# A three-block network on one core: projection rounds, score tiles, sample banks and the Fourier block's forward half rearranged

## The chip, the cores and the metric

The program runs on one core of a Trainium2 chip, in float32. The metric is the device time of one execution in microseconds; where several executions stand beside each other, their median is given.

## The reference, cut to what matters

The input x is 4 images of 32 channels and 96 by 96 pixels. It goes through four residual blocks, each with a group norm of one channel per group ahead of it:

```python
x = x + _L0_conv_ref(_gn(x), ...)   # halo attention: 8x8 queries against 14x14 keys, 4 heads
x = x + _L1_conv_ref(_gn(x), ...)   # deformable 3x3 convolution with mask
x = x + _L2_conv_ref(_gn(x), ...)   # rfft2, two 16x16 corners of modes mixed by w1 and w2, irfft2; plus a Chebyshev-Fourier branch
x = x + _L3_conv_ref(_gn(x), ...)   # q, k, v by 1x1 and depthwise 3x3; irfft2(rfft2(q) * rfft2(k)) * v in 8x8 patches
```

In the attention block q, k and v come from one 1x1 convolution (w_qkv); sim = q . (k + rel), softmax over 196 keys, times v. In the Fourier block the norm is (x - mean) * rstd per channel of an image, and everything up to the mode mixing is linear in x.

## The kernel before

x_sb holds the whole x as 128 partitions (image, channel) by 9216 pixels. The four blocks run one after the other; each is a block of five instruction streams (SP, ACT, DVE, POOL, PE) that are written out by hand and joined by semaphores, and a new block begins when all streams of the last have ended.

**Projection** (stage_attention, first block, tiles ap_). PE multiplies the padded, normalised image xp by a block-diagonal weight wbd. A key matmul (L224) makes three padded rows, a query matmul (L229) four rows of queries, a value group (L249, `values`) four matmuls of 128 pixels into one bank of vps. DVE copies keys to kp (L193), ACT writes queries to a ring of two rows qrow (L204) and value groups to a ring of two rows vrow (L218), and SP stores both rings to DRAM (L174, L177). PE runs 12 rounds of two keys and two queries, then 5 rounds of two keys, then all 21 value groups.

**Attention** (second block, tiles at_). 144 windows of 8 by 8 queries; a PE loop of four windows. For a window, PE makes the scores of two pairs of images (L436, `scores(p)`): four matmuls of 32 rows by 128 columns, one for each of two images and two halves of the heads. DVE takes the maxima (L358), ACT exponentiates (L412), POOL scales (L340), PE transposes (L447), DVE and ACT evacuate the transposes (L368, L404), PE multiplies by the values (L459), and DVE adds to x_sb (L379). On DVE the maxima of pair 0, the residual and the evacuation stand in this order.

**Deformable convolution, near stage** (tiles dn_). 24 tiles of 4 rows, 8 steps of 12 columns each. In a step PE spreads weights (L1147, `spread(s + 1)`), DVE and ACT make the tent weights from it (`relu`, L1341, L1253), PE samples (L1161 and L1163, `sample(s)`, into the bank sps) and DVE keeps the samples (L1348, `keep(s)`). In the PE stream `sample(s)` waits for `keep(s - 1)`. Between spread and sample stands a filler: at k = 0 the turn of pixel rows (L1133), at k = 1 to 3 a third of the last tile's contraction (L1173, `contract`, bank ops), at k = 5 to 7 a third of the offset convolution (L1123, `conv`, bank cps) of the tile four ahead, at k = 4 nothing. The convolution waits for its slab of the image, a DMA. DVE adds the contraction to x_sb behind the keep of k = 4 (L1355, `residual`), and ACT evacuates the convolution (L1215).

**Fourier block, forward half** (stage_fourier, first block, tiles ff_ and fo_). DVE takes the statistics of x_sb (L1517), ACT the root (L1564); DVE normalises eight image rows at a time (L1536), PE turns them (L1586, `turn`), DVE copies the turned rows to xt (L1542), and PE transforms along the width (L1593, `along_width`), 12 groups. Then y is turned in ten quarters (L1615, DVE copies in L1559), and PE transforms along the height to z (L1620) and to the Chebyshev coefficients (L1627). A second block (fb_) mixes the modes and goes back; `stage_fftconv` (tiles fc_) is the last.

## Time and profile before

| | |
|---|---|
| runs of the kernel before | 1907.17, 1895.21, 1892.32 us; median 1895.21 |
| the profiled execution | 1907.17 us, span 1905.4 us |
| projection / attention / deformable near stage | 24 to 97.7 / 97.7 to 854.2 / 854.2 to 1357.5 us |
| Fourier forward half / the rest | 1367.1 to 1433.7 / 1433.7 to 1905.4 us |
| busy in the span | PE 87%, DVE 73%, ACT 62%, POOL 39% |

The stage borders are starts of a block's first instruction in the timeline. The profiled execution is the slowest of the three runs, 12 us above the median. Busy shares are averages over stages with different limits, so a change in one stage has to be read from the rows of that stage.

### The profile page before, as it was taken

Reading aid. Unit: us, or ns where it says so; the run is one execution under the profiler, and the core shown is the slowest. Engines: PE = TensorE matmul, PEld = TensorE weight load, DVE = VectorE, ACT = ScalarE, POOL = GpSimd, SP = SyncE. Lnnn points to the kernel's source line nnn. Section 1 sums busy time; section 2 is a strip of 40 time slices with the busy share of each in tenths; the row PEclk is TensorE's granted clock in tenths of the full one; section 3 lists DMA queues with packets and bytes.
Section 4 is the critical chain, followed back from the end, with each engine's and each line's share of the span. In section 5 each row is a group of like instructions: output and inputs, shape, how many; then the busy total and the mean of one; then the engine's idle time right before and its main releaser. Section 6 shows DMA issues by size and latency. Waiting matters only on the chain. (4 is left out here: it accounts for less than half of the span.)

```text
span 1905.4 us, 60932 instructions
## 1 busy us (share of the span) xinstructions
PE 1649.2 (87%) x22501; PEld 1149.3 (60%) x22501; DVE 1397.0 (73%) x2722; ACT 1172.2 (62%) x3699; POOL 743.5 (39%) x675
## 2 busy tenths in 40 slices
PE   4779999999999999983698888989398599999998
PEld 3556666666666666651355555555297277777776
DVE  5148888888888888883588787878652787777774
ACT  2358888888888888872677787877212234343432
POOL 0057887887887878861232333323100000000000
PEclk9959999999999999995799999999795799999999
DMA  4410100000000100005567666675240131322220
GB/s 165 145 36 25 28 25 27 24 28 27 25 28 23 29 23 28 25 15 155 160 192 198 177 190 189 187 191 141 47 70 2 46 73 45 79 52 72 55 69 18
DMA packets 163667, 149.33 MB, mean 78 GB/s; under 512 B 60030, under 2 KB 150887, under 8 KB 163383
## 3 DMA queue, kind: packets, MB, share of 16 engines
q1 hardware_dynamic: 163478, 146.72, 28.5%
q8 instruction: 130, 2.13, 0.5%
q14 instruction: 59, 0.48, 0.1%
HBM read 83.09 MB, written 45.89 MB: 68 GB/s over the span
## 5 line engine op out<-in xcount | busy, mean ns | idle before, releaser
L412 ACT ACTIVATE at_probs<-at_sc,at_nmx 128x196 f32<-128x196 f32 x1152 | 473.7, 424 | 119.5 <-DVE at_nmx L358 117.4
L340 POOL TENSOR_TENSOR at_probs<-at_probs,at_rs 128x784 f32<-128x784 f32 x288 | 430.5, 1495 | 160.1 <-DVE at_rs L363 160.0
L358 DVE TENSOR_REDUCE at_nmx<-at_sc 128x4 f32<-128x784 f32 x288 | 277.7, 964 | 128.1 <-PE at_sc L436 128.1
L447 PE MATMUL at_pt<-at_ident,at_probs 128*98 128x128 f32 x2304 | 314.7, 280 | 40.4 <-DVE at_pts L368 39.7
L447 PEld LDWEIGHTS at_pt<-at_ident,at_probs 128*98 128x98 f32 x2304 | 243.4, 129 | 142.6 <-POOL at_probs L340 78.0
L436 PE MATMUL at_sc<-at_kw,at_qw 32*128 32x196 f32 x2304 | 275.1, 358 | 12.0 <-POOL at_qw L329 8.0
L1253 ACT ACTIVATE dn_mix<-dn_mps 128x432 f32<-128x432 f32 x384 | 183.2, 532 | 99.1 <-PE dn_mps L1147 98.8
L412 ACT ACTIVATION_READ_ACCUMULATOR at_probs<-at_sc,at_nmx 128x1 f32 x1152 | 235.1, 204 | 0.0
L1341 DVE TENSOR_SCALAR dn_mix<-dn_mps 128x432 f32<-128x432 f32 x384 | 213.6, 598 | 19.2 <-PE dn_mps L1147 19.1
L436 PEld LDWEIGHTS at_sc<-at_kw,at_qw 32*128 32x128 f32 x2304 | 186.4, 189 | 66.0 <-issue 55.4
L2130 PEld LDWEIGHTS fc_qps<-fc_wk,fc_xs 99*128 99x128 f32 x1728 | 200.6, 194 | 31.1 <-issue 28.9
L2130 PE MATMUL fc_qps<-fc_wk,fc_xs 99*128 99x128 f32 x1728 | 214.1, 281 | 1.1 <-DMA fc_xs<-in_ones 1.1
L1161 PEld LDWEIGHTS dn_sps<-dn_mix,dn_patch 128*32 128x32 f32 x6144 | 145.1, 111 | 100.7 <-DVE dn_sampled L1348 57.7
L368 DVE COPY at_pts<-at_pt 98x512 f32<-98x512 f32 x288 | 196.2, 681 | 0.9 <-PE at_pt L447 0.8
L1161 PE MATMUL dn_sps<-dn_mix,dn_patch 128*32 128x96 f32 x6144 | 172.5, 250 | 27.9 <-issue 14.3
L379 DVE SCALAR_TENSOR_TENSOR x_sb<-at_ov,at_hm,x_sb 128x64 f32 (+1 forms) x576 | 163.5, 284 | 29.4 <-PE at_ov L459 4.4
L2058 DVE SCALAR_TENSOR_TENSOR fc_vsb<-fc_hv,fc_tap,fc_vsb 128x768 f32<-128x768 f32 x192 | 183.7, 1010 | 0.0
L404 ACT COPY at_pts<-at_pt 98x512 f32<-98x512 f32 x288 | 171.9, 597 | 6.5 <-PE at_pt L447 6.5
L1348 DVE COPY dn_sampled<-dn_sps 128x432 f32<-128x432 f32 x192 | 116.2, 605 | 74.8 <-PE dn_sps L1163 70.2
L459 PE MATMUL at_ov<-at_pts,at_vs 98*32 98x256 f32 x2304 | 156.8, 390 | 1.0 <-DVE at_pts L368 1.0
L2003 ACT COPY fc_qk<-fc_qps 128x512 f32<-128x512 f32 x72 | 42.2, 586 | 168.8 <-PE fc_qps L2130 168.8
L335 POOL TENSOR_TENSOR at_kw<-at_kp,at_relhw 128x196 f32<-128x196 f32 x144 | 86.4, 600 | 95.1 <-POOLq L156 95.1
(179 smaller groups left out, 2051.4 us busy)
## 6 DMA issues: line engine op xcount, KB each, us to landing
fc_xs<-fc_xp SPq DMA_DIRECT2D x144, 120.0 KB
dn_slab<-near_image SPq DMA_DIRECT2D x72, 200.0 KB, 4.2
at_vs<-attention_values SPq DMA_DIRECT2D x288, 49.0 KB
dn_offs<-near_maps SPq DMA_DIRECT2D x24, 486.0 KB
near_corners<-dn_split SPq DMA_DIRECT2D x24, 486.0 KB
dn_stack<-near_corners SPq DMA_DIRECT2D x48, 243.0 KB
dn_patch<-near_pixels SPq DMA_DIRECT2D x24, 384.0 KB
attention_values<-ap_vrow SPq DMA_DIRECT2D x21, 256.0 KB, 2.3
```

The costliest lines, as they stand in the source:

```text
L340: nc.gpsimd.tensor_tensor(probs[s][p][:, :, :, :], probs[s][p][:, :, :, :], rs[s][:, 2 * p:2 * p + 2, :].unsqueeze(3).broadcast_to([P, 2, ...
L358: nc.vector.tensor_reduce(nmx[s][:, 2 * p:2 * p + 2, :], sc[p][:, :, 0:2 * NK].rearrange("p b (j k) -> p b j k", j=2), AX.X, ALU.max, nega ...
L368: nc.vector.tensor_copy(pts[s][b][:, :, :, :], pt[b % 2][0:HK, :].rearrange("p (c j q) -> p c j q", c=2, j=2)).then_inc(even_ready, 1)
L404: nc.scalar.copy(pts[s][b][:, :, :, :], pt[b % 2][0:HK, :].rearrange("p (c j q) -> p c j q", c=2, j=2)).then_inc(odd_ready, 1)
L412: nc.scalar.activation(probs[s][p][:, b, j, :], sc[p][:, b, NK * j:NK * j + NK], ACT.Exp, bias=nmx[s][:, 2 * p + b, j:j + 1], accum_out=su ...
L436: mm = nc.tensor.matmul(sc[p][:, b, NK * j:NK * j + NK], qw[s][r, 2 * j:2 * j + 2, :], kw[s][r, :], start=True, stop=True)
L447: mm = nc.tensor.transpose(pt[b % 2][0:HK, o:o + P], probs[s][p][:, b % 2, j, HK * c:HK * c + HK], ident[:, :])
L1161: nc.tensor.matmul(sps[C * g:C * g + C, 2 * PX * b:2 * PX * b + 2 * PX], patch[t % 2][:, k, C * b:C * b + C], fours[:, :, g, :], start=Tru ...
L1253: nc.scalar.activation(mix[s % 2][b][:, :], mps[b][:, 0:COLS], ACT.Relu).then_inc(mix_act, 1)
L1341: nc.vector.tensor_scalar(mix[s % 2][b][:, :], mps[b][:, 0:COLS], 0.0, None, ALU.max).then_inc(mix_dve, 1)
L2058: mm = nc.vector.scalar_tensor_tensor(to, at, tap[:, t:t + 1], to, ALU.mult, ALU.add)
L2130: mm = nc.tensor.matmul(qps[m][:, P * b:P * b + P], rows(i, b, dy * W + P * j, P), wk[:, dy, :], start=(dy == 0), stop=(dy == 2))
```

## The change

Five parts are changed together.

- **Projection:** the loops are written out as 21 rounds. A round has two keys and two queries (as long as there are any) and one value group; ACT and SP follow the same rounds, with a semaphore of its own for each ring.
- **Scores:** each matmul of 128 columns becomes two of 64 (h), so a pair's scores take eight matmuls in place of four. The PE loop body of four windows grows by 32 matmuls.
- **Near stage:** sps becomes two banks, and `sample(s)` waits for `keep(s - 2)`. The contraction moves into the bank of the convolution (ops = cps). So `conv(j, 0)` waits, from j = 5, for the residual of the tile before (semaphore added), and `contract(t, 0)` for the evacuation of the convolution ahead (maps_ready).
- **Fourier forward half:** PE turns x_sb itself, un-normalised, with the identity that the attention block has loaded. The statistics are taken by DVE between its copies, and the norm is applied later: z is scaled by rstd in its ACT copy, the mean is taken out of z[0, 0, 0] and, by a row of constants (cft_ones), out of the coefficients flat. Copies of xt and yt are shared by DVE and ACT. The transforms along the width and the height go by two halves of 64 columns. SP loads fw, fh, ch and ones first.
- **Norms:** the semaphore var_ready is replaced by a count of step_done.

```diff
--- before.py
+++ after.py
...
+                for i in range(ROUNDS):
+                    if i < NROW:
+                        store_queries(i)
+                    if i < NVG:
+                        store_values(i)
...
-                def both(i):
-                    for s in range(2):
-                        key_rows(i, s)
-                        query_rows(i, s)
-                both(0)
-                with pe.Fori(1, NROW) as i:
-                    both(i)
-                with pe.Fori(NROW, KROWS // 2) as i:
-                    for s in range(2):
-                        key_rows(i, s)
-                pixels = xp[:, :, :].rearrange("p r c -> p (r c)")
-                for g in range(NVG):
...
+                for i in range(ROUNDS):
+                    for h in range(2):
+                        if i < KPAIRS:
+                            key_rows(2 * i + h)
+                        if i < NROW:
+                            query_rows(i, h)
+                    if i < NVG:
+                        values(i)
...
                     for j in range(2):
-                        for b in range(2):
-                            r = slice(C * (2 * p + b), C * (2 * p + b) + C)
-                            mm = nc.tensor.matmul(sc[p][:, b, NK * j:NK * j + NK], qw[s][r, 2 * j:2 * j + 2, :], kw[s][r, :],
-                                                  start=True, stop=True)
+                        for h in range(2):
+                            for b in range(2):
+                                r = slice(C * (2 * p + b), C * (2 * p + b) + C)
+                                mm = nc.tensor.matmul(sc[p][Q64 * h:Q64 * h + Q64, b, NK * j:NK * j + NK], qw[s][r, 2 * j + h, :], kw[s][r, :],
+                                                      start=True, stop=True)
...
-        sps = psum("sps", [P, 512])
-        ops = psum("ops", [P, 512])
+        sps = [psum(f"sps{i}", [P, 512]) for i in range(2)]
         cps = psum("cps", [P, 512])
+        ops = cps
...
                     if j >= 1:
                         pe.wait_ge(maps_ready, j)
+                    if j >= 5:
+                        pe.wait_ge(added, j - 4)
...
-                if s >= 1:
-                    pe.wait_ge(mix_dve, kept_count(s - 1))
+                if s >= 2:
+                    pe.wait_ge(mix_dve, kept_count(s - 2))
...
             def contract(t, k):
                 if k == 0:
                     pe.wait_ge(mix_dve, kept_count(DSTEPS * t + DSTEPS - 1))
+                    pe.wait_ge(maps_ready, min(t + 5, DTILES))
                     if t >= 1:
                         pe.wait_ge(added, t)
...
+                def keep(g):
+                    dve.wait_ge(turned, g + 1)
+                    if g >= 2:
+                        dve.wait_ge(y_done, g - 1)
+                    nc.vector.tensor_copy(xt[g % 2][:, 0:4, :].rearrange("p r n -> p (r n)"), tps[g % 2][0:W, 0, :]).then_inc(xt_dve, 1)
+                for g in range(G8):
+                    keep(g)
+                    for k in range(18 * g // G8, 18 * (g + 1) // G8):
+                        nc.vector.bn_stats(stats[:, k, :], x_sb[:, k * 512:(k + 1) * 512]).then_inc(step, 1)
...
+                dve.wait_ge(z_sb, 1)
+                nc.vector.tensor_tensor(z[:, 0, 0, 0:1], z[:, 0, 0, 0:1], back_shift[:, 1:2], ALU.add)
+                dve.wait_ge(z_done, 3)
+                nc.vector.scalar_tensor_tensor(flat[:, :], yps[0][:, 0:2 * M1 * M2], rstd, flat_shift[:, :], ALU.mult, ALU.add)
...
                     act.wait_ge(z_done, k + 1)
-                    nc.scalar.copy(z[:, :, 8 * k:8 * k + 8, :], zps[k][:, :].rearrange("p (y k r) -> p k y r", y=8, r=2)).then_inc(z_sb, 1)
-                act.wait_ge(z_done, 3)
-                nc.scalar.copy(flat[:, :, :, :], yps[0][:, 0:2 * M1 * M2].rearrange("p (b a r) -> p a b r", b=M2, r=2)).then_inc(z_sb, 1)
+                    nc.scalar.activation(z[:, :, 8 * k:8 * k + 8, :], zps[k][:, :].rearrange("p (y k r) -> p k y r", y=8, r=2),
+                                         ACT.Copy, scale=rstd).then_inc(z_sb, 1)
...
+                def turn(g):
+                    if g >= 2:
+                        pe.wait_ge(xt_dve, g - 1)
+                        pe.wait_ge(xt_act, g - 1)
+                    for r in range(LRows):
+                        o = (LRows * g + r) * W
+                        mm = nc.tensor.transpose(tps[g % 2][0:W, r // 4, P * (r % 4):P * (r % 4) + P], x_sb[:, o:o + W], ident[:, :])
+                    mm.then_inc(turned, 1)
+
+                def along_width(g):
+                    pe.wait_ge(xt_dve, g + 1)
+                    pe.wait_ge(xt_act, g + 1)
+                    if g >= 2:
+                        pe.wait_ge(y_sb, g - 1)
+                    for r in range(LRows):
+                        for i in range(2):
+                            n = slice(64 * i, 64 * i + 64)
+                            mm = nc.tensor.matmul(yps[g % 2][n, FW * r:FW * r + FW], xt[g % 2][:, r, n], fw[:, :], start=True, stop=True)
+                    mm.then_inc(y_done, 1)
...
+                turn(0)
+                turn(1)
                 pe.wait_ge(loaded_first, 64)
...
+                for g in range(G8):
+                    along_width(g)
+                    if g + 2 < G8:
+                        turn(g + 2)
...
                 for k in range(KY):
-                    pe.wait_ge(yt_sb, (2 * k + 1) // 4 + 1)
+                    yt_ready((2 * k + 1) // 4)
                     for part in range(2):
-                        mm = nc.tensor.matmul(zps[k // 8][:, 64 * (k % 8):64 * (k % 8) + 64], yt[:, 2 * k + part, :], fh[:, part, :],
-                                              start=(part == 0), stop=(part == 1))
+                        for i in range(2):
+                            n = slice(64 * i, 64 * i + 64)
+                            mm = nc.tensor.matmul(zps[k // 8][n, 64 * (k % 8):64 * (k % 8) + 64], yt[:, 2 * k + part, n], fh[:, part, :],
+                                                  start=(part == 0), stop=(part == 1))
...
```

On PE, the end of the projection's keys-only loop (ps is the bank of keys and queries, vps that of values) and the first value groups, before:

```order
L224 ISA [waits ap_keys_out]
L224 MATMUL ap_ps<-at_xp,at_wbd 128x306
L129 REGISTER_ALU
L224 ISA [waits ap_keys_out]
L224 MATMUL ap_ps<-at_xp,at_wbd 128x306
L240 REGISTER_ALU
L240 COMPARE_AND_BRANCH
L249 MATMUL ap_vps<-at_wbd,at_xp 128x128 x8
L249 MATMUL ap_vps<-at_wbd,at_xp 128x128 [waits ap_values_out]
L249 MATMUL ap_vps<-at_wbd,at_xp 128x128 x3
```

and the third round of the change:

```order
L226 MATMUL ap_ps<-at_xp,at_wbd 128x306 [waits ap_keys_out]
L232 MATMUL ap_ps<-at_xp,at_wbd 128x384 [waits ap_queries_out]
L226 MATMUL ap_ps<-at_xp,at_wbd 128x306 [waits ap_keys_out]
L232 MATMUL ap_ps<-at_xp,at_wbd 128x384 [waits ap_queries_out]
L240 MATMUL ap_vps<-at_wbd,at_xp 128x128 [waits ap_values_out]
L240 MATMUL ap_vps<-at_wbd,at_xp 128x128 x3
```

The value groups have moved from behind all keys to a place between them.

On PE, step k = 5 of the second tile in the near stage (mps is the bank of the spread, added counts residuals), before:

```order
L1147 MATMUL dn_mps<-dn_stack,dn_selw 128x432 [waits dn_mix_dve]
L1147 MATMUL dn_mps<-dn_stack,dn_selw 128x432 [waits dn_mix_act]
L1123 MATMUL dn_cps<-dn_slab,dn_wconv 32x384 [waits dn_maps_ready,dn_slab_in1]
L1123 MATMUL dn_cps<-dn_slab,dn_wconv 32x384 x3
L1161 MATMUL dn_sps<-dn_mix_0,dn_patch 32x96 [waits dn_mix_dve,dn_mix_act]
```

and in the change:

```order
L1148 MATMUL dn_mps<-dn_stack,dn_selw 128x432 [waits dn_mix_dve]
L1148 MATMUL dn_mps<-dn_stack,dn_selw 128x432 [waits dn_mix_act]
L1124 MATMUL dn_cps<-dn_slab,dn_wconv 32x384 [waits dn_added,dn_maps_ready,dn_slab_in1]
L1124 MATMUL dn_cps<-dn_slab,dn_wconv 32x384 x3
L1162 MATMUL dn_sps<-dn_mix_0,dn_patch 32x96 [waits dn_mix_dve,dn_mix_act]
```

The matmuls stand where they stood; the convolution has a further wait, and the sample behind it in the stream with it.

On DVE, the beginning of the Fourier block behind the statistics (ff_rows are normalised rows, ff_tps turned ones in PSUM), before:

```order
L1536 TENSOR_SCALAR ff_rows<-x_sb,ff_agg 128x768 [waits ff_step]
L1536 TENSOR_SCALAR ff_rows<-x_sb,ff_agg 128x768
L1542 COPY ff_xt<-ff_tps 96x1024 [waits ff_turned]
L1536 TENSOR_SCALAR ff_rows<-x_sb,ff_agg 128x768 [waits ff_turned]
L1542 COPY ff_xt<-ff_tps 96x1024 [waits ff_turned]
```

and from the first instruction on in the change:

```order
L1525 COPY ff_xt<-ff_tps 96x512 [waits ff_turned]
L1529 BN_STATS ff_stats<-x_sb 128x6
L1525 COPY ff_xt<-ff_tps 96x512 [waits ff_turned]
L1529 BN_STATS ff_stats<-x_sb 128x6 x2
L1525 COPY ff_xt<-ff_tps 96x512 [waits ff_y_done,ff_turned]
```

The normalising pass is gone, the copies are half as long, and the statistics stand between them.

## Rows read from the trace of the kernel before

**Rows 1.** Windows, projection: window; busy us of PE, PEld, DVE, ACT, POOL; clock; DMA; GB/s.

```profile
24.00:54.30 30.30, 30.26 (x95) 19.36 (x96) 11.71 (x25) 11.29 (x23) 0.00 (x0) 1.00 0.34 133
...
61.70:97.70 36.00, 21.61 (x170) 19.63 (x168) 0.95 (x2) 12.31 (x21) 0.00 (x0) 1.00 0.55 154
```

**Rows 2.** Waits, 24 to 97.6 us: total us, times, longest.

```profile
ACT ap_vrow L218 <- DMA attention_values<-ap_vrow: 18.9, 18, 2.3
```

**Rows 3.** Timeline, projection: start, us, engine, line, operation [idle before].

```profile
53.51 0.68 PE L224 MATMUL ap_ps<-at_xp,at_wbd 128*128 x2
...
54.68 1.19 PE L224 MATMUL ap_ps<-at_xp,at_wbd 128*128 x4
...
61.96 3.78 PE L249 MATMUL ap_vps<-at_wbd,at_xp 128*128 128x128 f32 x32
...
66.09 0.59 ACT L218 COPY ap_vrow<-ap_vps 128x512 f32<-128x512 f32 x1 [1.57 <-DMA attention_values<-ap_vrow]
...
94.03 0.59 ACT L218 COPY ap_vrow<-ap_vps 128x512 f32<-128x512 f32 x1 [0.30 <-DMA attention_values<-ap_vrow]
```

**Rows 4.** Tile of the scores, 200 to 800 us: min/median/max ns.

```profile
L436 PE MATMUL at_sc<-at_kw,at_qw x1888: 324/324/428, 201.7 to 799.7; 32*128 32x196 f32 x189
```

**Rows 5.** Tile of the last block’s forward transform, the same columns.

```profile
L2150 PE MATMUL fc_fps<-fc_qk,fc_dft x1152: 376/376/428, 1534.0 to 1897.1; 64*64 64x256 f32 x192
```

**Rows 6.** Timeline, one attention window.

```profile
504.11 0.93 PE L436 MATMUL at_sc<-at_kw,at_qw 32*128 32x196 f32 x8
...
507.38 0.68 DVE L368 COPY at_pts<-at_pt 98x512 f32<-98x512 f32 x1
...
508.21 1.05 PE L447 MATMUL at_pt<-at_ident,at_probs 128*98 128x128 f32 x8 [0.30 <-DVE at_pts L368]
...
509.19 0.60 PE L436 MATMUL at_sc<-at_kw,at_qw 32*128 32x196 f32 x4
```

**Rows 7.** Waits, deformable stage, 1000 to 1300 us (17 tiles).

```profile
PE dn_cps L1123 <- DMA dn_slab<-near_image: 8.1, 8, 1.6
...
PE dn_sps L1161 <- issue: 14.3, 10, 3.0
...
PE dn_sps L1161 <- DVE dn_sampled L1348: 6.3, 18, 0.4
```

**Rows 8.** Timeline, one tile, at the residual and the convolution.

```profile
1194.82 0.72 DVE L1355 TENSOR_TENSOR x_sb<-x_sb,dn_ops 128x384 f32<-128x384 f32 x1
...
1195.02 0.86 PE L1123 MATMUL dn_cps<-dn_slab,dn_wconv 96*32 96x384 f32 x8
...
1197.02 0.86 PE L1123 MATMUL dn_cps<-dn_slab,dn_wconv 96*32 96x384 f32 x8
```

**Rows 9.** Timeline, samples of the last tile.

```profile
1350.07 0.87 PE L1161 MATMUL dn_sps<-dn_mix,dn_patch 128*32 128x96 f32 x32 [0.25 <-DVE dn_sampled L1348]
...
1351.84 0.87 PE L1161 MATMUL dn_sps<-dn_mix,dn_patch 128*32 128x96 f32 x32 [0.81 <-DVE dn_sampled L1348]
```

**Rows 10.** Timeline, PE in the Fourier block’s forward half.

```profile
1380.87 3.57 PE L1586 MATMUL ff_tps<-fo_ident,ff_rows 128*96 128x128 f32 x16 [23.83 <-DVE ff_rows L1536]
...
1384.28 1.88 PE L1593 MATMUL ff_yps<-fo_fw,ff_xt 96*128 96x40 f32 x16
...
1386.88 1.88 PE L1593 MATMUL ff_yps<-fo_fw,ff_xt 96*128 96x40 f32 x16
...
1414.54 7.70 PE L1615 MATMUL ff_tps<-fo_ident,fo_y 128*96 128x128 f32 x40 [0.60 <-ACT fo_y L1568]
...
1422.08 7.78 PE L1620 MATMUL ff_zps<-fo_fh,fo_yt 96*128 96x64 f32 x64
...
1429.65 3.53 PE L1627 MATMUL ff_yps<-fo_ch,fo_yt 96*128 96x8 f32 x16
```

**Rows 11.** Timeline, last block, inverse transform in 64-column halves.

```profile
1602.18 0.69 PE L2164 MATMUL fc_ips<-fc_dft,fc_prod 128*64 128x64 f32 x16
```

**Rows 12.** Windows, Fourier, with the granted clock.

```profile
1381.00:1415.00 34.00, 33.40 (x292) 33.10 (x292) 20.75 (x23) 5.12 (x12) 0.00 (x0) 0.95 0.57 100
```

245 lines of the change are left out of this document (110 added, 135 removed).

## The prediction

> **What bounds the kernel now.** PE is busy 87% of the span, but the change touches four stages with different limits, so I read the stage borders first, then in each stage the windows, the waits of PE and of those it waits for, and the timeline of one repetition. In the projection the reader is to see that PE, dense in the first stretch (30.26 of 30.30 us), is busy only 21.61 of the last 36.00 us [rows 1]: the value copies wait 18.9 us for a ring row to be stored [rows 2]. In attention one window takes 509.19 - 504.11 = 5.08 us, and the transposes wait 0.30 us for an evacuation on DVE [rows 6]: a chain through PE and DVE, not one engine. In the near stage a step with a filler takes 1197.02 - 1195.02 = 2.00 us [rows 8], while samples that only wait for the single bank follow each other in 1351.84 - 1350.07 = 1.77 us [rows 9]. So the bank is the limit only where PE has no filler. In the Fourier block PE idles 23.83 us until the first normalised rows and then has no gap to speak of (33.40 of 34.00 us busy) [rows 10, 12].
>
> **Projection.** A key and a query together take 54.68 - 53.51 = 1.17 us, and the 32 records of four value groups 3.78 us, 0.945 a group [rows 3]. Twelve rounds with queries are now 12 x (2 x 1.17 + 0.945) = 39.4 us, plus the 30.3 - 24 x 1.17 = 2.2 us by which the first stretch is slower than its pace (the start). Five rounds of two keys and a group, a key at half of 1.17, are 5 x 2.11 = 10.6 us. From 24.0 this ends at 76.2. A round is longer than the 1.55 us that the stores need per group (nine pairs of copies between 66.09 and 94.03: 3.10 a pair [rows 3]), so the stores are hidden until there; the last four groups run at the stores' pace, and the last copy ends near 83.1, against 94.03 + 0.59 = 94.62 now: **-11.5**. Counting a key at its whole 0.68 us gives -9. The DMAs have room: 0.34 x 30.3 + 0.55 x 36.0 = 30 us of transfers [rows 1] in 59. SP now stores queries and values alternately; a value store can queue behind a query's, which the 2.1 to 3.3 us of a round cover, and not the last four. If those go at half the pace, it is -8; if the slow start is also filled, -14.
>
> **Scores.** The last scores matmul of a group lasts 428 ns where the others last 324 [rows 4]; I read the 104 ns as the part of a 128-column weight load that nothing covers. The nearest row with 64 columns and several tiles at once shows 428 against 376, so 52 ns [rows 5]. Of the 52 ns gained I give 12 back for eight matmuls where four stood: -0.04 us a group. Only the group of pair 0 is in the chain, as its maxima stand on DVE ahead of the residual and the evacuation that the transposes wait for; the group of pair 1 has the 0.30 us of idle PE [rows 6] as slack. 144 x 0.04 = **-5.8**. With both groups in the chain it is -12; if the long one is not the load, and the added matmuls cost 20 ns, +3.
>
> **Near stage.** The gain is bounded by what PE idled for a keep: 6.3 us in 17 tiles [rows 7], 8.9 in 24. Most steps have a filler and run at PE's 2.00 us, and there a free bank changes nothing; it works at k = 4 and in the last four tiles, which have no convolution. I take half, -4.8, since the tent weights can end the wait next. The new wait costs: the residual runs from 1194.82 for 0.72 us, to 1195.54, and the convolution behind it would start then and not at 1195.02 [rows 8]; with the semaphore, 0.58 us. Behind it in PE's stream are the sample of k = 5 and all that follows, so PE gets it back nowhere. It is covered in tiles whose slab is late: 8 of 17, by 1.0 us in the mean [rows 7]. It concerns 19 tiles: 19 x 9/17 x 0.58 = +5.8. The added wait of the contraction for the evacuated convolution I cost at nothing, because the whole step k = 0 lies between them. Sum **+1**; bounds -9 (no cost) and +11 (19 x 0.58, no cover, no gain).
>
> **Fourier forward half.** The turns no longer wait for statistics: the two first ones start with the block at 1367.1 and take the same 3.57 us [rows 10] at the low clock; with the last copy and the four first loads the width transform starts near 1371.3 and not at 1384.28: **-13**. The statistics move beside the loop, on DVE, which gives half of its copies to ACT and drops the normalising pass. DVE was busy 20.75 of 34.00 us [rows 12] with both; half of that and at most the 13 us of the old prologue make 23 us, which the loop just hides; without that cover it costs the difference. A group of the loop takes 2.60 us now (1386.88 - 1384.28) [rows 10]. In the last block 16 records of 64-column halves over all rows take 0.69 us, 43 ns each with the end of the last [rows 11]; the 32 records that a group now has are at most 1.38 us, and about 1.0 without that end counted twice, plus half of 3.57 halved again by the clock, 0.89, for the turn. I take 2.1 us, so 0.5 saved in each of 12 groups: **-6** (-3 to -7). The y turns (7.70 us) keep their transposes, 0. The height transform and the coefficients, 1433.18 - 1422.08 = 11.1 us now [rows 10], become 160 records at 29 to 43 ns, 4.7 to 6.9 us: **-5.9**. The root, its table load and the small operations of the norm stand beside this and the y turns; if they end last, it costs up to 3. The stage: **-24.9**, bounds -30 and -18. The rewritten norms cost nothing: one semaphore for another.
>
> The halves of a row use the same rows of the array, staggered in the trace [rows 11], and there they overlap. The Trainium skill ("TensorE: Matmul & The Clock Gate", Part 3, The mechanism) says that a weight load overlaps running matmuls only where the row group differs; by it the halves would gain nothing, 11.9 us less. The row disagrees, at 43 ns a record, but it stands in another stage.
>
> **Sum.** -11.5 - 5.8 + 1 - 24.9 = -41.2. The profiled execution would go from 1907.2 to 1866.0; it stands 12 us above the median 1895.2, so the forecast for the median is **1854**.
>
> **Rivals.** (a) The banks pay in full and the convolution's wait is hidden: near stage -9, 1844. For it: the slab is often the later [rows 7]. Against: residual and convolution collide in the tile shown [rows 8]. (b) The scores gain nothing or pay 3 us: 1863. For it: DVE and PE hand over to each other all along, and a wait taken out in one place can come up in the next. (c) The halves do not overlap (no gain along width and height): 1866; against it, [rows 11]. (d) In the Fourier loop the granted clock stays at the low level, 1.2 GHz. Before, it was 0.95 of full over a loop with PE busy 33.40 of 34.00 us [rows 12]; now PE pauses between turns and transforms. 16 small records took 3.53 us at the low clock where 16 others took 1.88 [rows 10], so a group goes from 2.1 to 4.0 us, 12 groups +23: 1877. Against it: the clock rose in the same place after the same 16 turns, and the pauses are short.
>
> (e) On the other side: the attention loop on PE, 33 passes of four windows, grows by 32 matmuls a pass and is fetched anew in each. What a fetch can cost stands in the near stage: PE waited 14.3 us in 10 places for nothing but its own instructions, the longest 3.0 [rows 7]. 33 x 3.0 = 99: 1953, slower than before from 41 / 33 = 1.25 us a pass on. Against it: a window now shows no such gap; its 5.08 us are filled by the chain [rows 6]. The Trainium skill ("Runtime: NRT & Kernel Launch", Instruction fetch mechanics) says that a taken branch out of the window of two pages forces a fetch, and that crossing a block in straight code is mostly hidden; the 14.3 us, in straight code, disagree with the second half, and no row before tells of the first.
>
> **How the numbers follow.** The forecast 0.58, (a) 0.14, (b) 0.12, (c) 0.04, (d) 0.05, (e) 0.03, anything else 0.04, spread about. One per cent is 19 us, about what a measurement of this kernel can tell from no change: faster means under 1876. Faster: 0.58 + 0.14 + 0.12 + 0.04, half of (d) and half of the rest, 0.92; within 1%: 0.05, the other halves; slower: (e), 0.03. The range goes from 1830, nearly all low bounds together, to 1878, (d) and all of the moderate high bounds; it leaves out (e) and mixtures, under 2 in 10.
>
> **What would show it.** Projection: value copies from the first rounds on, the last before 85 us, and few waits of ACT for attention_values. Scores: a last matmul nearer its median, and a window of 5.04 us. Near stage: PE waiting at the convolution for DVE's residual, about 0.5 us in half of the tiles, and no wait for keeps but at k = 4. Fourier: first width transform 4 us after the block's start, groups near 2.1 us. Wrong would be the whole if PE shows gaps at the loop's branch in attention, or if the clock falls in the Fourier loop.

## The result and the profile after

Over twelve runs each the median went from 1918.2 to 1845.1 us. Executions of one kernel differ here by up to 3%, in the profiles mostly by how long the granted clock stays low in the Fourier block, so the ratio, 0.9694 with a 95% interval from 0.9652 to 0.9736, compares only runs within 1.5% of the fastest of their kernel, seven of twelve before and all twelve of the change. A single profile against a single profile would mislead, and the table has two of the change.

The forecast was 1854 us, 41 us below 1895.2, the median of the three runs then shown. The time lies in the range, and the gain is larger than forecast: 50 to 66 us by the interval of the ratio. That 1854 stands only 9 us from 1845 is in part luck, as the three runs had a median 23 us below that of the twelve; from 1918.2 the same sum would have given 1877.

| stage, us | before | change | change, second profile | forecast of the step |
|---|---|---|---|---|
| projection | 73.7 | 59.5 | 60.2 | -11.5 |
| attention | 756.5 | 746.1 | 745.8 | -5.8 |
| near stage | 503.1 | 486.2 | 484.6 | +1 |
| Fourier forward half | 66.6 | 60.3 | 49.9 | -24.9 |
| Fourier back half | 61.6 | 56.0 | 54.8 | 0 |
| last block | 410.0 | 410.0 | 410.1 | 0 |
| whole span | 1905.4 | 1852.7 | 1839.4 | -41.2 |

**Projection.** In the change's waits of this stretch (total us, times, longest) the value copies wait for a store 3.7 us in 4 places, where it was 18.9 in 18 [rows 2]:

```profile
ACT ap_vrow L213 <- DMA attention_values<-ap_vrow: 3.7, 4, 1.4
```

Its timeline has the copies of two rounds without queries and the last copy (start, duration):

```profile
72.12 0.59 ACT L213 COPY ap_vrow<-ap_vps 128x512 f32<-128x512 f32 x1 [1.34 <-PE ap_vps L240]
...
74.05 0.59 ACT L213 COPY ap_vrow<-ap_vps 128x512 f32<-128x512 f32 x1 [1.34 <-PE ap_vps L240]
...
80.12 0.59 ACT L213 COPY ap_vrow<-ap_vps 128x512 f32<-128x512 f32 x1 [1.45 <-DMA attention_values<-ap_vrow]
```

A round without queries takes 74.05 - 72.12 = 1.93 us, not the 2.11 of the sum, and the last copy ends at 80.7 instead of 83.1. In [rows 3] it was 94.62.

**Scores.** The longest scores matmul of the change is 376 ns where it was 428 [rows 4]; the median is the same:

```profile
L436 PE MATMUL at_sc<-at_kw,at_qw x3668: 324/324/376, 199.7 to 779.9; 32*64 32x196 f32 x194
```

The 52 ns are what the sum took from [rows 5]. One window of the change, which answers to [rows 6]:

```profile
505.81 0.89 PE L436 MATMUL at_sc<-at_kw,at_qw 32*64 32x196 f32 x16
...
509.87 1.07 PE L447 MATMUL at_pt<-ident,at_probs 128*98 128x128 f32 x8 [0.21 <-DVE at_pts L367]
...
510.87 0.89 PE L436 MATMUL at_sc<-at_kw,at_qw 32*64 32x196 f32 x16
```

It is 510.87 - 505.81 = 5.06 us long where it was 5.08, and the sixteen records end 0.04 us after their start sooner (0.89, not 0.93). Half of that reaches the window.

**Near stage.** The waits of PE over the same 300 us as in [rows 7]:

```profile
PE dn_cps L1124 <- DMA dn_slab<-near_image: 7.9, 10, 1.6
...
PE dn_mps L1148 <- ACT dn_mix L1255: 3.0, 14, 0.2
PE dn_mps L1148 <- issue: 2.3, 1, 2.3
PE dn_cps L1124 <- DVE x_sb L1357: 1.7, 5, 0.3
PE dn_sps L1164 <- issue: 1.3, 1, 1.3
```

The wait of the samples for a keep (6.3 us) has no row any more. The convolution's wait for the residual is there, 1.7 us in 5 places, and the spread now waits 3.0 us for ACT's tent weights. And "issue", time for which the profile shows no reason but the supply of instructions, is 3.6 us where it was 14.3 ahead of the samples: nothing in the prediction had moved that. One place of the new wait, against [rows 8]:

```profile
1174.35 0.68 DVE L1357 TENSOR_TENSOR x_sb<-x_sb,dn_cps 128x384 f32<-128x384 f32 x1
1175.17 0.86 PE L1124 MATMUL dn_cps<-dn_slab,dn_wconv 96*32 96x384 f32 x8 [0.35 <-DVE x_sb L1357]
1177.18 0.86 PE L1124 MATMUL dn_cps<-dn_slab,dn_wconv 96*32 96x384 f32 x8
```

**Fourier forward half.** The first profile of the change, PE alone, against [rows 10]:

```profile
1326.27 3.62 PE L1594 MATMUL ff_tps<-ident,x_sb 128*96 128x128 f32 x16 [10.84 <-PEq L647]
...
1330.99 1.93 PE L1605 MATMUL ff_yps<-fo_fw,ff_xt 96*64 96x40 f32 x32 [1.10 <-DMA fo_ones<-in_cft_ones]
...
1334.73 1.94 PE L1605 MATMUL ff_yps<-fo_fw,ff_xt 96*64 96x40 f32 x32
...
1372.56 8.43 PE L1624 MATMUL ff_tps<-ident,fo_y 128*96 128x128 f32 x40 [0.53 <-ACT fo_y L1569]
...
1380.91 4.21 PE L1631 MATMUL ff_zps<-fo_fh,fo_yt 96*64 96x64 f32 x128
```

and the same profile's window over the loop, with the granted clock behind the busy times:

```profile
1331.00:1372.00 41.00, 41.00 (x464) 35.91 (x464) 16.65 (x27) 10.51 (x21) 2.16 (x1) 0.50 0.68 121
```

The turns begin with the block and the transforms 4.7 us later, as forecast; then a group takes 1334.73 - 1330.99 = 3.74 us where 2.1 was forecast, because the clock is at 0.50, the lower of its two levels (1.2 GHz), over the whole loop, with PE busy 41.00 of 41.00 us. That is rival (d). The second profile of the same kernel shows the other case:

```profile
1324.75 3.62 PE L1594 MATMUL ff_tps<-ident,x_sb 128*96 128x128 f32 x16 [10.42 <-PEq L647]
...
1328.48 1.26 PE L1605 MATMUL ff_yps<-fo_fw,ff_xt 96*64 96x40 f32 x32
...
1330.68 1.13 PE L1605 MATMUL ff_yps<-fo_fw,ff_xt 96*64 96x40 f32 x32
...
1332.75 1.13 PE L1605 MATMUL ff_yps<-fo_fw,ff_xt 96*64 96x40 f32 x32
...
1343.52 0.84 PE L1605 MATMUL ff_yps<-fo_fw,ff_xt 96*64 96x40 f32 x22 [1.94 <-issue]
...
1353.74 1.09 PE L1605 MATMUL ff_yps<-fo_fw,ff_xt 96*64 96x40 f32 x17 [3.65 <-issue]
```

```profile
1328.00:1350.00 22.00, 19.95 (x377) 17.37 (x376) 15.01 (x24) 9.52 (x19) 3.64 (x1) 0.98 0.96 172
1350.00:1361.00 11.00, 6.83 (x93) 6.09 (x90) 2.71 (x5) 1.98 (x5) 0.00 (x0) 0.62 0.63 116
```

At the upper level a group is 1332.75 - 1330.68 = 2.07 us, the forecast. But PE twice waits for its instructions, 1.94 and 3.65 us, and the clock falls in the second of these gaps.

### The profile page after: what moved, and what is told of

The parts are those of the page before. It is cut to its first block and busy times, and to the rows that moved or that the text cites. A ratio compares the mean times of both kernels' runs of the same rounds, so it can differ in the third digit from the quotient of the medians.

```text
span 1852.7 us, 65733 instructions
## 1 busy us (share of the span) xinstructions
PE 1638.9 (88%) x25077; PEld 1087.3 (59%) x25077; DVE 1392.6 (75%) x2710; ACT 1180.9 (64%) x3716; POOL 748.6 (40%) x675
## 5 line engine op out<-in xcount | busy, mean ns | idle before, releaser
L447 PE MATMUL at_pt<-ident,at_probs 128*98 128x128 f32 x2304 | 329.1, 280 | 31.9 <-DVE at_pts L367 29.4
L447 PEld LDWEIGHTS at_pt<-ident,at_probs 128*98 128x98 f32 x2304 | 230.0, 129 | 169.4 <-issue 80.6
L436 PE MATMUL at_sc<-at_kw,at_qw 32*64 32x196 f32 x4608 | 260.3, 342 | 11.8 <-POOL at_qw L328 7.7
L411 ACT ACTIVATION_READ_ACCUMULATOR at_probs<-at_sc,at_nmx 128x1 f32 x1152 | 254.7, 221 | 0.0
L436 PEld LDWEIGHTS at_sc<-at_kw,at_qw 32*64 32x64 f32 x4608 | 148.3, 133 | 73.7 <-issue 55.0
L403 ACT COPY at_pts<-at_pt 98x512 f32<-98x512 f32 x288 | 177.1, 615 | 4.3 <-PE at_pt L447 4.3
L1162 PE MATMUL dn_sps<-dn_mix,dn_patch 128*32 128x96 f32 x6144 | 167.1, 249 | 0.8 <-issue 0.5
L1148 PE MATMUL dn_mps<-dn_stack,dn_selw 42*128 42x432 f16 x768 | 120.9, 353 | 17.3 <-DMA dn_stack<-near_corners 5.0
```

The costliest lines, as they stand in the source:

```text
L403: nc.scalar.copy(pts[s][b][:, :, :, :], pt[b % 2][0:HK, :].rearrange("p (c j q) -> p c j q", c=2, j=2)).then_inc(odd_ready, 1)
L411: nc.scalar.activation(probs[s][p][:, b, j, :], sc[p][:, b, NK * j:NK * j + NK], ACT.Exp, bias=nmx[s][:, 2 * p + b, j:j + 1], accum_out=su ...
L436: mm = nc.tensor.matmul(sc[p][Q64 * h:Q64 * h + Q64, b, NK * j:NK * j + NK], qw[s][r, 2 * j + h, :], kw[s][r, :], start=True, stop=True)
L447: mm = nc.tensor.transpose(pt[b % 2][0:HK, o:o + P], probs[s][p][:, b % 2, j, HK * c:HK * c + HK], ident[:, :])
L1162: nc.tensor.matmul(sps[s % 2][C * g:C * g + C, 2 * PX * b:2 * PX * b + 2 * PX], patch[t % 2][:, k, C * b:C * b + C], fours[:, :, g, :], st ...
```

## The experiments

Stage times of every profile, in us. fw and bk are the Fourier block's forward and back half; low is the length of the stretch of low clock that reaches into the start of the forward half. It begins 6 to 10 us ahead of the block, in PE's idle time behind the near stage, so it is longer than the part that slows the block:

| kernel | proj. | attention | near | fw | bk | low |
|---|---|---|---|---|---|---|
| near_only | 73.6 | 748.8 | 496.3 | 69.9 | 56.7 | 23.9 |
| one_sample_bank | 74.1 | 752.2 | 503.4 | 96.7 | 60.8 | 88.7 |
| fourier_only | 73.2 | 756.5 | 496.5 | 49.9 | 62.0 | 10.2 |
| projection_only | 59.8 | 760.4 | 492.4 | 96.6 | 53.9 | 88.7 |
| scores_only | 73.9 | 748.1 | 498.7 | 67.2 | 61.2 | 23.9 |
| whole_width | 60.0 | 745.5 | 490.0 | 75.1 | 62.1 | 75.1 |
| rows_bank | 59.8 | 746.2 | 486.9 | 50.0 | 54.7 | 13.7 |
| dense_starts | 60.9 | 749.2 | 490.7 | 63.6 | 57.0 | 13.7 |
| rows_bank_again | 60.8 | 753.3 | 484.6 | 49.9 | 54.8 | 13.7 |
| late_weights | 59.7 | 746.1 | 484.0 | 54.6 | 53.4 | 10.2 |
| early_weights | 59.7 | 746.1 | 502.6 | 58.6 | 61.1 | 58.0 |

The kernel before has 23.9 us of low clock there, the first profile of the change 61.4, the second 13.7.

**near_only.** The kernel before with the near stage's lines of the diff above: sps as two banks, ops = cps and the two new waits.

> The kernel before with the near stage's part alone: two sample banks, contraction and map convolution in one. In the profiles the near stage went from 503 to 486 us. Theory 1: this comes from the second bank itself, because PE's instructions run further ahead of the engine when a sample need not wait for the last keep, so a gap in its instruction supply is covered; then the stage is 486 us here too, PE waits under 6 us before samples for nothing but its instructions (17 us before), and the kernel is 17 us faster. Theory 2: those gaps fall differently in every execution and the bank gives only the shorter step k = 3 and the last tiles, less the convolution's wait; then the stage is 497 to 503 us and the kernel within 6 us.

Ratio 0.9963 (0.9917 to 1.001), not told from no change. PE's waits in the same 300 us:

```profile
PE dn_cps L1125 <- DMA dn_slab<-near_image: 11.1, 9, 3.0
...
PE dn_cps L1125 <- DVE x_sb L1358: 2.4, 7, 0.4
PE dn_sps L1163 <- issue: 2.3, 2, 1.2
```

The wait for keeps is gone and that for instructions small, as by theory 1, but the stage is 496.3 us, near theory 2. The slab is late by 11.1 us here, and PE itself ran longer, as the waits of all profiles show below.

**one_sample_bank.** The kernel before with the bank shared and its waits, and one sample bank:

```diff
-        ops = psum("ops", [P, 512])
         cps = psum("cps", [P, 512])
+        ops = cps
...
+                    if j >= 5:
+                        pe.wait_ge(added, j - 4)
```

> The kernel before with contraction and map convolution in one bank and their new waits, but one sample bank as before: the cost of the new wait alone. By the prediction's sum, 19 tiles x 9/17 x 0.58 = 5.8 us longer, with the step of the convolution's first third 0.3 us longer in the mean. If the slab's lateness covers all of it, 0 to 2 us. Theory 1 on the second bank expects the instruction gaps before samples as in the kernel before, near 15 us.

Ratio 1.0002 (0.992 to 1.0085). PE's waits in 1000 to 1300 us, and the window over the unaltered Fourier block:

```profile
PE dn_cps L1125 <- DVE x_sb L1358: 6.8, 9, 0.9
PE dn_sps L1163 <- DVE dn_sampled L1351: 6.3, 18, 0.4
PE dn_sps L1163 <- issue: 5.1, 6, 1.8
```

```profile
1377.00:1445.00 68.00, 67.16 (x321) 64.12 (x322) 25.69 (x31) 5.12 (x12) 0.00 (x0) 0.51 0.30 51
```

The new wait is 6.8 us in 9 places, 0.76 each, so with one bank it is somewhat dearer than the sum had it (0.58 in 9 of 17); over the whole stage 8.5 us. The stage is no longer for it (503.4 against 503.1), while the time that PE waits for instructions is lower by as much (9.3 us against 17.5 between the first and the last keep). The Fourier block, whose code is that of the kernel before, ran 68 us at 0.51: a low clock over the whole loop needs no part of the change.

Waits of PE between the first and the last keep, from the profiles of this case:

| sample banks | for a keep, us | for instructions, us | first to last keep, us |
|---|---|---|---|
| one: before, one_sample_bank, fourier_only, projection_only, scores_only | 14.0, 14.6, 14.1, 15.5, 14.0 | 17.5, 9.3, 11.3, 6.0, 9.4 | 423, 425, 419, 412, 419 |
| two: near_only, change, whole_width, dense_starts, change_again, late_weights | 1.3, 2.0, 2.8, 1.2, 2.9, 1.3 | 3.3, 4.1, 5.2, 6.7, 1.1, 2.8 | 418, 406, 410, 409, 405, 405 |

Left out are rows_bank and rows_bank_again, which lack the convolution's wait, and early_weights, whose added loads run beside the last tiles (8.5 us for instructions, 421 from first to last keep).

The keep's wait falls by about 12 us in every profile. The instructions' wait falls from 10.7 to 3.9 us in the mean, with one overlap (6.0 and 6.7). The convolution's wait gives back 2.7 to 5.8, and the spread's wait for ACT's tent weights, at most 0.3 with one bank, 3.0 to 4.6; the slab is late by 11 to 12 with one bank and 8 to 15 with two. All of PE's waits in the stretch add up to 36 to 45 us with one bank and 25 to 31 with two, 12 less in the mean. The stretch is 11 us shorter in the mean (419.4 to 408.8).

The cleanest pair is near_only against one_sample_bank, which differ in the second bank alone: the waits add up to 30.5 and 44.9 us, the stretch to 418 and 425. Most of the other 8 us went into PE's own work, busy 385.9 us at a mean granted clock of 0.96 in near_only and 378.9 at 0.98 in one_sample_bank. So the shorter waits are the bank's; that the stretch itself shrinks by 11 us is seen only in kernels that have the other parts too.

**fourier_only.** The kernel before with the Fourier part (and the identity kept).

> The kernel before with the Fourier part alone. In the profile of the change the granted clock stayed at half from the start of this block to the y turns, and the forward half took 60 us where 42 were forecast. If the block's own work does that, the clock is 0.50 through the width loop here too, the forward half takes 60 us and the kernel is 6 to 12 us faster. If it hangs on what went before (the near stage's end 9 us earlier, another phase of the run), the loop may be at full clock, the forward half near 42 us and the kernel 25 us faster.

Ratio 0.9872 (0.9771 to 0.9973). Here the clock rose 3.6 us after the block's start, groups took 2.07 us, and the forward half 49.9, not 42. PE waited 1.19 and 3.41 us for instructions in the loop:

```profile
1376.07 0.79 PE L1602 MATMUL ff_yps<-fo_fw,ff_xt 96*64 96x40 f32 x21 [1.19 <-issue]
...
1386.01 0.67 PE L1602 MATMUL ff_yps<-fo_fw,ff_xt 96*64 96x40 f32 x16 [3.41 <-issue]
```

The clock fell 1.1 us behind the second gap, and the last groups and the first y turns ran at the low level. So 42 was out of reach also where the clock rose at once.

**whole_width.** The change, with one matmul in place of two halves in `along_width`:

```diff
-                        for i in range(2):
-                            n = slice(64 * i, 64 * i + 64)
-                            mm = nc.tensor.matmul(yps[g % 2][n, FW * r:FW * r + FW], xt[g % 2][:, r, n], fw[:, :], start=True, stop=True)
+                        mm = nc.tensor.matmul(yps[g % 2][:, FW * r:FW * r + FW], xt[g % 2][:, r, :], fw[:, :], start=True, stop=True)
```

> The changed kernel with the transform along the width by whole 128-column matmuls as in the kernel before, all else as in the change. Theory A: the halves are what keeps the granted clock low; then it rises within the first few groups as before, a group takes 2.6 us in place of 3.74 us, the loop 31 us in place of 41.6, and the kernel is 10 us below the change. Theory B: the un-normalised turns or the pauses at the start keep it low; then the loop is at half clock and a group takes near 1.94 + 3.5 = 5.4 us, some 20 us slower than the change.

The median of its four runs is 1865.2 us (1839.6 to 1889.1), ratio to the kernel before 0.9741 (0.9578 to 0.9903). The loop's window:

```profile
1334.00:1391.00 57.00, 56.81 (x272) 56.05 (x272) 17.47 (x28) 10.81 (x22) 2.97 (x1) 0.50 0.50 88
```

The clock is low without the halves too, so theory A falls; a group takes 4.99 us at the low level against 3.74 with halves, and at the upper level 2.60 [rows 10] against 2.07. The runs spread over 49 us, the change's over 22. The halves are worth most where the clock is low.

**projection_only** and **scores_only.** The kernel before with the rounds (and the norms' counts), and with the eight score matmuls.

> The kernel before with the projection's rounds alone (and the norms' semaphore). In the profiles the projection went from 73.7 to 59.5 us and attention from 756.5 to 746.1 us, most of the latter in its first twelve windows, at the low clock (72.3 to 63.9 us). Theory 1: the shorter stretch at the low clock in attention comes of the projection's new end; then both are seen here, 59.5 and 747 us, and the kernel is 23 us faster. Theory 2: it comes of the split scores; then the projection is 59.5 and attention stays at 752 to 757 us, 14 us faster.

> The kernel before with the split scores alone. Theory 1: windows at full clock go from 5.087 to 5.066 us as in the change's profile, 3 us in all, and the first twelve windows stay near 72 us; attention 753 us. Theory 2: the first twelve windows too are shorter, near 64 us, attention 746 us. The prediction's own -0.04 us a window would be 5.045 us.

The ratios are 0.9954 (0.9897 to 1.001) and 1.0214 (1.0032 to 1.0396). The one profile of scores_only carries no loss (its span is 1892.8 us), and its four runs reach from 1895 to 1938, so they prove little. The stages are clearer. The projection is 59.8 us with the rounds alone. The windows behind the first twelve take 664.8 to 665.0 us in all five kernels with the old scores and 661.3 to 663.0 with the new: -2 to -3.7 us. The first twelve windows take 72.3, 68.1, 64.8, 72.3 and 76.2 us in those five (before, one_sample_bank, near_only, fourier_only, projection_only) and 67.7, 63.9, 64.1, 64.1 and 67.7 with the new scores (scores_only, change, whole_width, rows_bank, dense_starts). They follow the stretch of low clock at the block's start, which the windows of near_only and projection_only show:

```profile
96.80:124.10 27.30, 19.55 (x106) 13.90 (x108) 11.28 (x22) 15.11 (x61) 14.71 (x17) 0.50 0.11 32
```

```profile
81.90:136.50 54.60, 45.72 (x250) 31.01 (x250) 24.77 (x52) 28.44 (x114) 27.05 (x28) 0.50 0.10 30
```

Both have the old scores, and the new rounds went with the longer stretch. So the 8.4 us that the change's first profile gained there are not shown to be the projection's doing; whether the new scores shorten the stretch (27 to 44 us against 27 to 55) stays open, as rows_bank_again, with the new scores, had 44 us of it and 72 us for the twelve windows.

**rows_bank** and **rows_bank_again.** The change with the contraction in the bank of the turned pixel rows:

```diff
-        ops = cps
         rps = psum("rps", [P, 512])
+        ops = rps
...
-                    if j >= 5:
-                        pe.wait_ge(added, j - 4)
...
-                    pe.wait_ge(maps_ready, min(t + 5, DTILES))
+                    pe.wait_ge(pixrow_ready, min(t + 6, DTILES))
```

> The changed kernel with the contraction in the bank of the turned pixel rows and not in that of the map convolution; so the convolution waits for no residual. The convolution waited 2.7 to 5.8 us for DVE's residual in three profiles with two sample banks. If that wait is paid, the stretch from first to last keep, 406 to 418 us, loses 3 to 6 us and the wait is 0. If the slab is the next to be late, its waits (8.6 to 15.2 us) grow by as much and nothing is gained. It also tests the second bank once more: waits of PE for nothing but its instructions under 6 us, for keeps under 3 us.

> The changed kernel with the contraction in the bank of the pixel rows once more, beside the change on the same chip. If the convolution's saved wait (2.7 to 5.8 us) were worth its size, its runs lie 3 to 6 us below the change's; if the slab is late instead, within 2 us of them. Near stage 484 to 491 us either way, PE's wait for keeps 1 to 3 us and for its instructions 2 to 7 us.

The convolution's wait for the residual is gone, and the slab is late instead:

```profile
PE dn_cps L1122 <- DMA dn_slab<-near_image: 10.0, 11, 2.3
```

The near stage is 486.9 and 484.6 us against 486.2 and 484.6, and the medians on the same chip are 1847.5 us (rows_bank_again) and 1848.0 (the change). The saved wait is worth nothing. The ratio to the kernel before is 0.9867 (0.9771 to 0.9963) for rows_bank and 0.9689 (0.9628 to 0.975) for rows_bank_again, the same kernel on two chips: the size of the gain hangs on how the kernel before ran beside it.

**dense_starts.** The change with matmuls whose results are overwritten:

```diff
+                for i in range(4):
+                    nc.tensor.matmul(zps[0][:, :], ident[:, :], x_sb[:, 512 * i:512 * i + 512], start=True, stop=True)
                 turn(0)
                 turn(1)
```

and two such in `ov[0]` ahead of attention's first scores.

> The changed kernel with matmuls added whose results are overwritten: two of 128 by 512 in PE's stream at the start of attention, where PE idles until 86.6 us, and four at the start of the Fourier block, ahead of the first turns (some 6.8 us at the low clock). Theory A: the granted clock rises sooner after dense matmuls, as it did in the projection (from 24.0 to 26.9 us); then the width loop runs at full clock, 25 us and not 41.6, the forward half takes 50 us and not 60.3, and attention's first twelve windows are below 63.9 us. Theory B: the clock comes back when it does, whatever PE runs; then the loop may be low as in the change, and the forward half is 6 us longer, 66 us.

```profile
1335.00:1350.70 15.70, 13.70 (x138) 9.11 (x138) 6.14 (x10) 4.85 (x8) 6.89 (x1) 0.83 0.73 135
1350.70:1384.20 33.50, 31.27 (x350) 27.24 (x350) 12.67 (x20) 8.07 (x16) 0.00 (x0) 0.50 0.52 91
```

The clock rose 5.5 us into the block, later than the 3.6 to 4.1 us of fourier_only, rows_bank, rows_bank_again and change_again, and fell again in a gap of 4.2 us for instructions, for the rest of the loop. The first twelve windows took 67.7 us, not under 63.9. So theory A has no support here. The runs have a median of 1867.5 us, 11 above rows_bank on the same chip, and a ratio to the kernel before of 0.9886 (0.9838 to 0.9935). The added work bought nothing.

**change_again.** The change for a second profile; it stands in the table above.

> The change unaltered, for a second profile. In the profiles so far the granted clock was low in the Fourier block's width loop for anything from 10 to 89 us, in unaltered code too. If that is chance of the execution, this profile may show another length than the 61.4 us of the first, and the forward half anything from 50 to 60 us, with projection 59.5 to 60 us and the last block 410.0 us as always. If it is a property of the change, the forward half is 60 us again.

Ratio to the kernel before 0.9716 (0.9629 to 0.9804). The forward half is 49.9 us, as in fourier_only, rows_bank and rows_bank_again; the 60.3 of the first profile went with the low clock, which is no fixed property of the change.

**late_weights.** The change, with SP ahead of the eight loads of fo_wts and fo_l1w waiting for the loop's end:

```diff
+                sp.wait_ge(y_done, G8)
                 for g in range(NG):
                     w = (w1, w2)[g // 2]
```

> The changed kernel with SP holding the loads of the mixing weights back until the width loop has ended; so no other transfers run beside the loop, and the back half waits for its weights. At full clock the written-out loop showed two gaps of PE for its own instructions (1.2 and 3.4 us, 1.9 and 3.6 us), and the clock fell in the longer one. Theory 1: the packets of instructions stand behind the weights in the DMA queues; then the gaps are under 0.5 us each, and if the clock is high at the loop's start it stays so and the forward half is 42 to 45 us. Theory 2: PE at full clock runs through its instructions faster than they are brought in any case; then the gaps stay. The two halves together are longer by 15 to 30 us, since the weights come late.

```profile
1327.90:1350.80 22.90, 22.42 (x460) 20.00 (x456) 17.18 (x28) 10.98 (x23) 2.69 (x1) 1.00 0.06 13
```

```profile
1366.60 0.91 PE L1632 MATMUL ff_zps<-fo_fh,fo_yt 96*64 96x64 f32 x12 [5.46 <-issue]
...
1378.34 0.38 PE L1769 MATMUL fb_pp<-fo_flat,ident 32*32 32x8 f32 x32 [9.21 <-PEq L1479]
```

Without transfers beside it the whole loop ran at full clock without a gap, in 22.9 us. A gap came back, 5.46 us, as soon as the weights were under way (DMA share 1.15). This bears out theory 1 in that the gaps come and go with the transfers beside the written-out code. The traces also show the instructions on their way, in packets of 16 KB on a queue of their own (q8), beside the weights on q1. In rows_bank from 1340 to 1358 us (packets, MB, share of the 16 DMA engines):

```profile
q1 hardware_dynamic: 3455, 3.46, 113.3%
q8 instruction: 2, 0.03, 1.0%
```

In the loop of late_weights these packets started 5.5 to 6.4 us apart, and PE never waited. Beside the weights, in fourier_only, change_again, rows_bank and rows_bank_again, they started 10 to 13 us apart, and every gap for instructions in the forward half, eleven in six profiles, ended 1.4 to 1.8 us after such a packet had landed. So PE waited for its next packet. What holds the packet back is not shown: the two kinds stand on different queues, and the profile counts both on the same 16 engines.

The halves together take 108.0 against 104.7 us in the second profile of the change, and the ratio to the kernel before is 0.9815 (0.9716 to 0.9913): nothing is gained over the change.

**early_weights.** The change with those loads issued behind the last store of the near stage's SP stream, into a buffer of the whole program:

```diff
                 if t + 3 < DTILES:
                     load_maps(t + 3)
+            load_weights(sp)
```

> The changed kernel with the loads of the mixing weights (4.5 MB) issued at the end of the near stage's SP stream, where no other transfers run in its last 14 us, into a buffer of the whole program; the Fourier block only waits for them. With the weights held back, the written-out width loop had no gaps for instructions, but the back half waited. If the weights in the queues are what delays the instructions, the forward half has no gap over 0.6 us and takes 42 to 46 us where the change took 49.9 (with the clock high at the loop's start), the back half stays at 54 to 57 us, and the kernel is 4 to 8 us below the change. If the clock stays low from the block's start, the forward half is 60 us as in the first profile of the change and nothing is gained. Rival: the loads end later than the near stage and delay its last tiles or the Fourier block's first loads; then the near stage is 2 us longer or the first width transform later than 4.3 us after the block's start, and the gain is lost.

Median 1867.4 us, five of six runs between 1864 and 1875, one at 1841; ratio to the kernel before 0.9792 (0.971 to 0.9875). PE's waits in 1300 to 1330 us, and the loop's window:

```profile
PE dn_mps L1149 <- issue: 4.4, 1, 4.4
PE dn_sps L1163 <- issue: 2.4, 1, 2.4
```

```profile
1346.90:1388.00 41.10, 40.76 (x464) 35.65 (x462) 17.34 (x28) 11.01 (x23) 2.86 (x1) 0.50 0.03 7
```

The gaps left the loop and appeared in the near stage's last tiles, beside the loads: the near stage took 502.6 us, so the rival of the expectation came about. The loop ran at the low clock in the profile, so what a loop without gaps would give there at the upper level is not shown. No version tried here is shown to beat the change.

## Why the time lay in the range, and where the prediction's steps failed

**Projection, right, undersized.** The mechanism came as written: stores hidden in the rounds, the last groups at the stores' pace. The stage lost 13.7 us in the mean (59.5 to 60.9 in nine profiles against 73.2 to 74.1), not 11.5. The term for a round without queries was 2.11 us and measured 1.93, 0.9 us in five rounds; the twelve rounds with queries ended near 64.2 and not at 65.6. So the end at the stores' pace began earlier.

**Scores, right mechanism, oversized.** The step "-0.04 us a group, 144 x 0.04" failed in its last factor: the group lost its 0.04 us and the longest matmul its 52 ns, but a window only 0.02. The transposes' wait for DVE went from 0.30 to 0.21 us, so part of the gain went into a shorter wait; why the window did not get the rest is not shown. Over the windows behind the first twelve it is -2 to -3.7 us instead of -5.8.

**Near stage, wrong.** The step that the gain is bounded by 6.3 / 17 x 24 = 8.9 us and half of it can be had failed twice. The wait for a keep over the whole stretch was 14.0 us, not 8.9, because the 300 us that I scaled from leave out the last tiles, which wait most, and nearly all of it went, 12 us, not half. And PE's waits for instructions, which I had left as they were, are 7 us less in the mean with the second bank (3.3 against 9.3 in near_only and one_sample_bank). That PE's instructions then run ahead and cover a late packet fits both columns of the table, but the ranges touch, and no run shows it by itself. The new wait was sized well with one bank (6.8 us in 300), and with two it is 1.7 to 2.4 us in 300.

The tent weights, named as what can end the wait next, do so for 3.0 to 4.6 us. Where the convolution's wait is removed, the slab is late (rows_bank). Forecast +1, measured -11 in the mean of the stretch, of which near_only by itself shows only the shorter waits.

**Fourier, sizes of the parts right, two steps wrong.** The start (3.8 to 4.7 us into the block), the group of 2.07 us at the upper level and the height transform with the coefficients (4.8 to 5.1 us) came as forecast. Two steps failed. First, that the clock rises as soon as PE has run its first turns: of ten profiles with the old or the new code unaltered it did so in seven, 3 to 4 us after the first turn, and in three (one_sample_bank, projection_only, the change's first) it stayed low over the whole loop. Why is open. Second, that written-out code costs nothing: at full clock the loop waited 5.6 us for instructions, and the clock fell in the longer gap. The rolled loop of [rows 10] had no such gap, and one instruction packet started on q8 during it where four did in change_again's. The prediction named a fall of the clock in this loop as a sign that the whole would be wrong; it came, and the time still lay in the range.

So the half is worth -18 us (three profiles near 68 to four near 50) where the clock rises with the first turns, and -36 (97 to 60) where it stays low. The forecast of -24.9 is too large for the first and too small for the second; no mean of the two can be read from profiles of single executions.

The Trainium skill ("TensorE: Matmul & The Clock Gate", Part 3, The mechanism) has weight loads overlap matmuls only of another row group; the halves of a row share theirs, and their 32 records take 1.13 us at the upper level where the 16 of 128 columns took 1.88 [rows 10]. The trace disagrees.

**Rivals.** (d) came about in one profile of the change. In the loop its price was nearly right, 12 x (3.74 - 2.07) = 20 us against the 23 of the sum; but the forward half took only 10 us more than in the second profile (60.3 against 49.9), as the loop at the low clock had no gaps for instructions, and the code of the kernel before pays 30 us for the same (97 against 67). (a) had the near stage about right in size, -9, but by waits for keeps alone.

(b) and (c) did not come. Nor did (e), the attention loop fetched anew: windows take 5.06 us in the change, with one of 5.35 and every twelfth at 5.15, and between 200 and 800 us no instruction packet moved on q8 in either kernel, so its premise failed. The Trainium skill ("Runtime: NRT & Kernel Launch", Instruction fetch mechanics) calls a block crossing in straight code mostly hidden. It was in late_weights' loop, and was not beside transfers (1.94, 3.65, 5.46 us).

**The sum.** The mean stage times, old against new parts, give -13.7 us for the projection, -7.5 for attention (in part the low stretch at its start), -10 for the near stage and -2 for the back half. With -18 for the forward half the sum is -51, with -36 it is -69. The ratio gives -50 to -66, and the medians of all runs -73. The forecast of -41.2 was short mainly by the near stage, +1 for -10, and by 2 us each in the projection, attention and the back half, while the Fourier term was 7 us too large where the clock rose.

## What to carry to other kernels

Before a stage's price is taken from one profile, look at how its clock stands there, and treat a stretch at the low level as a thing that may be 10 or 90 us long in the next run, as here; shorter work paid about double there (1.25 us a group for the halves at the low level, 0.53 at the upper). A wait measured in the middle of a stage is not to be scaled over its ends, where fillers are missing. A loop written out needs its instructions brought in while it runs, by the same DMA engines as the bulk loads beside it; look for gaps called "issue" where the two meet, and for the instruction packet that ends each.

## What the runs showed of the hardware

The unaltered Fourier block ran with its low stretch at 23.9, 88.7, 23.9, 88.7 and 23.9 us in five kernels (before, one_sample_bank, near_only, projection_only, scores_only), 66.6 to 96.7 us for the forward half, with PE busy nearly throughout the loop (67.16 of 68.00 us at 0.51 in one_sample_bank). Gaps for instructions in the written-out Fourier code were 1.2 to 5.5 us at full clock beside transfers with a DMA share of 1.1, and absent with a share of 0.06; in the near stage they reached 3.0 us [rows 7] at a mean share of 0.64. All 82 gaps for instructions of 0.4 us or more, in the near stage and the Fourier forward half of the fourteen profiles, ended 1.3 to 1.8 us after a 16 KB instruction packet on q8 had landed. In rows_bank, rows_bank_again and change_again the clock fell in the loop's second gap, of 3.6 to 3.7 us, and in fourier_only 1.1 us behind it, after 3.4 us.
